# First stage of a transformer kernel: loop replaced by straight code, a ring of eight PSUM banks, and scatters spread over the turn

**Trace summary.** One profiled execution on the slowest core, in us unless ns is written; L12 is line 12 of the kernel. 1 busy time (PEld: TensorE's weight loads), 2 busy tenths in 40 slices (PEclk: granted clock), 3 DMA queues, 4 the chain that ended last, 5 costly groups with the idle time before them and its releaser, 6 DMA issues.

```text
span 1482.3 us, 42350 instructions
## 1 busy us (share of the span) xinstructions
PE 1313.4 (89%) x16184; PEld 1144.7 (77%) x16185; DVE 1022.0 (69%) x2459; ACT 746.2 (50%) x1400; POOL 545.6 (37%) x576
## 2 busy tenths in 40 slices
PE   4789888989249999997599999999999999999977
PEld 3677667767239999996378888888888888888866
DVE  2677878786346555552387877878778778787773
ACT  1333433442125555553266665667566666666642
POOL 1125656556611122224724434344343344431000
PEclk9899999999759999998799999999999999999998
DMA  2001111152142222223100011100111001110000
GB/s 68 22 27 53 53 37 53 55 149 71 39 121 72 74 78 78 77 68 81 41 22 20 26 31 32 30 20 27 31 34 27 27 20 31 34 28 13 3 9 16
DMA packets 90329, 66.59 MB, mean 45 GB/s; under 512 B 24816, under 2 KB 81136, under 8 KB 90192
## 3 DMA queue, kind: packets, MB, share of 16 engines
q1 hardware_dynamic: 78592, 38.51, 9.3%
q0 software_dynamic: 11600, 26.10, 5.7%
HBM read 40.73 MB, written 23.86 MB: 44 GB/s over the span
## 4 chain that ended last, share of the span: by engine, by line
PE 47%; POOL 2%; DVE 2%; issue 1%; ACT 1%; DMA 0%; DVEq 0%; POOLq 0%; ACTq 0%
PE c_ps_w L83 21%; PE c_ps_w L1235 8%; PE c_ps_s L1201 5%; PE c_ps_w L1224 4%; PE c_ps_w L1252 4%; PE c_ps_w L1210 3%; PE c_ps_w L1154 2%; POOL c_back L1083 1%; DVE c_shifted L1532 0%; DVE c_shifted L1529 0%; DVE c_r_max L1531 0%; POOL k_X L1093 0%; DMA c_back<-sorted_y,k_y_row_of 0%; POOL c_back L1092 0%; ACT c_o_t L1384 0%
## 5 line engine op out<-in xcount | busy, mean ns | idle before, releaser
L1104 POOL TENSOR_TENSOR c_rstd<-c_var,c_minus_half 128x1 f32<-128x1 f32 x64 | 35.8, 560 | 445.1 <-DVE c_var L1512 445.1
L1083 POOL DMA_INDIRECT c_back<-sorted_y,k_y_row_of x128 | 136.1, 1063 | 37.3 <-issue 32.8
L91 POOL DMA_INDIRECT sorted_x<-f_XN,f_slot_of x128 | 131.5, 1027 | 38.3 <-issue 35.6
L1235 PEld LDWEIGHTS c_ps_w<-c_wo,c_o_t 128*128 128x128 f32 x1024 | 124.5, 196 | 23.7 <-ACT c_o_t L1384 20.4
L1235 PE MATMUL c_ps_w<-c_wo,c_o_t 128*128 128x128 f32 x1024 | 129.4, 281 | 14.1 <-ACT c_o_t L1384 10.5
L876 PE MATMUL d_ps_y<-e_w_all,d_h_t 128*128 x1136 | 138.6, 275 | 0.0
L876 PEld LDWEIGHTS d_ps_y<-e_w_all,d_h_t 128*128 128x128 f32 x1136 | 133.4, 192 | 0.1
L761 POOL DMA_DIRECT2D sorted_y<-d_y_rows x71 | 50.8, 715 | 220.4 <-DVE d_y_rows L792 216.1
L1356 ACT ACTIVATE c_q_t<-c_ps_w 128x512 f32<-128x512 f32 x128 | 74.8, 602 | 93.7 <-PE c_ps_w L83 92.4
L830 ACT ACTIVATE d_h_t<-d_ps_h,d_biases 128x256 f32<-128x256 f32 x284 | 111.9, 476 | 4.8 <-PE d_ps_h L83 4.6
L1529 DVE TENSOR_TENSOR c_shifted<-c_ps_s,c_mask 128x1024 f32<-128x1024 f32 x64 | 78.4, 1225 | 50.2 <-PE c_ps_s L1201 49.1
(11 more groups left out here) (240 smaller groups left out, 3608.5 us busy)
## 6 DMA issues: line engine op xcount, KB each, us to landing
d_x_rows<-sorted_x SPq DMA_DIRECT2D x71, 128.0 KB, 2.0
sorted_y<-d_y_rows POOLq DMA_DIRECT2D x71, 128.0 KB, 2.2
k_X<-in_x SPq DMA_DIRECT2D x16, 256.0 KB, 3.1
a_q_rows<-in_ctx SPq DMA_DIRECT2D x16, 256.0 KB, 3.5
c_ctx_rows<-in_ctx SPq DMA_DIRECT2D x16, 256.0 KB, 2.8
out<-k_X SPq DMA_DIRECT2D x16, 256.0 KB, 2.4
sorted_x<-f_XN,f_slot_of POOLq DMA_INDIRECT x128
e_w_all<-in_L_ffn_w SPq DMA_DIRECT2D x1, 2048.0 KB
```

The costliest lines, as they stand in the source:

```text
L91: pool.indirect_dma_start(out=sorted_x, out_offset=bass.IndirectOffsetOnAxis(ap=slot_of[:, choice, t:t + 1], axis=0), in_=XN2[:, t, :], in ...
L1083: pool.indirect_dma_start(out=back[:, choice, k, :], out_offset=None, in_=sorted_y, in_offset=bass.IndirectOffsetOnAxis(ap=y_row_of[:, cho ...
L1235: last = pe.matmul(w[:, 0:D], o_t[:, j, :], wo[:, j, :], start=(j == 0), stop=(j == J - 1))
```

**Starting point.**

- median of 3 runs: 1487.61 us (1484.45 to 1490.49)
- the profiled execution: 1483.95 us, span 1482.3 us
- busy, share of the span: TensorE 89%, VectorE 69%, ScalarE 50%, GpSimd 37%
- granted clock of TensorE, mean: 0.956 of full speed
- stage `phase_a`: from the start to about 398 us, TensorE's last matmul at 381.6 us
- first matmul of `phase_d`: at 426.7 us

**Reference program.**

```python
x = x + L0_xattn(layernorm(x), ctx)      # c = layernorm(x), q = ctx
#   s = (c @ w_c + b_c)[:, :, None] + (q @ w_q + b_q)[:, None, :] + einsum("bcd,bqd,d->bcq", c, q, w_cq) + b_cq
#   c2q = softmax(s, 2) @ q;  q2c = softmax(max(s, 2), 1) @ c
#   z = concat([c, c2q, c * c2q, c * q2c]) @ W_l.T + b_l
x = x + L0_ffn(layernorm(x))             # logits = xn @ gate_w + gate_b; top 2 of 8 experts
#   shared = gelu(xn @ ws1 + bs1) @ ws2 + bs2;  out = sum of 2 weighted experts + shared
x = x + L1_xattn(layernorm(x), ctx)      # 16 heads of 64
x = x + L1_ffn(layernorm(x))
```

**Modification.** The stage is written out without a loop, with 19 turns in each of which up to four groups (`a`, `b`, `c`, `d` = `t`, `t-1`, `t-2`, `t-3`) take part. All uses of PSUM are numbered in the order of TensorE (`filled`), use n takes bank n modulo 8, and TensorE waits for the reader of use n - 8. Order on every engine is new. TensorE marks each use in one semaphore, `full`, and the other engines wait for numbers of it. GpSimd's eight scatters are issued one by one between such marks, and those of the last group but one in the turn before the last. The first layer norm's normalisation (four operations per group) and `cw_t` go from VectorE to ScalarE, with a small operation on VectorE for the shift; the addition of `b_l` goes from VectorE to GpSimd; the second normalisation writes `XN2` directly, and GpSimd's copy is gone. The addition of the shared feed-forward comes in two halves. Rows of the context are loaded three groups ahead, not two. Matmuls and their shapes are the same. What is left out below is the body of the helpers, whose operations are those of before except as said.

```diff
...
-        ps_c, ps_q, ps_s, ps_c2q, ps_m, ps_z = (m.ps(n, [P, 512]) for n in ("ps_c", "ps_q", "ps_s", "ps_c2q", "ps_m", "ps_z"))
-        ps_a, ps_x = ps_c, ps_q
-        ps_h = [m.ps(f"ps_h{i}", [P, GW]) for i in range(2)]
...
+        ps_w = [m.ps(f"ps_w{i}", [P, 512]) for i in range(BANKS)]
...
+        TURNS = G + 3
+
+        def groups_of(t):
+            return tuple(g if 0 <= g < G else None for g in (t, t - 1, t - 2, t - 3))
...
+        def filled():
+            yield ("wl", 0)
+            for t in range(TURNS):
+                a, b, c, d = groups_of(t)
+                if a is not None:
+                    yield from (("ct", a), ("qt", a))
+                if c is not None:
+                    yield ("gate", c)
+                if d is not None:
+                    yield ("down", d, 0)
+                if a is not None:
+                    yield ("s", a)
+                if d is not None:
+                    yield ("down", d, 1)
+                if a is not None:
+                    yield ("mrow", a)
+                if b is not None:
+                    yield ("z", b)
+                if c is not None:
+                    yield ("sums", c)
+                if a is not None:
+                    yield from (("at", a), ("bcol", a))
+                if c is not None:
+                    yield from (("up", c, j) for j in range(SC // 2))
+                if a is not None:
+                    yield from (("c2q", a), ("q2c", a))
+                if c is not None:
+                    yield from (("up", c, j) for j in range(SC // 2, SC))
+                if b is not None:
+                    yield ("xt", b)
...
-            with sp.Fori(0, G // 2 - 1) as i:
-                for par in range(2):
-
-                    sp.wait_ge(c2q_psum, 2 * i + par + 1)
-                    load(2 * i + 2 + par, par)
+            for g in range(AHEAD, G):
+
+                sp.wait_ge(full, full_at("c2q", g - AHEAD))
+                load(g)
...
+            def root2(g):
+                pool.wait_ge(var2_ready, g + 1)
+                pool.tensor_tensor(rstd2[:], var2[:], minus_half[:], ALU.pow).then_inc(rstd2_ready, 1)
+
+            def offset_x(g):
+
+                pool.wait_ge(cnorm_ready, GT * (g + 1))
+                x_g = X[:, GT * g:GT * (g + 1), :]
+                pool.tensor_tensor(x_g, x_g, b_l[:].unsqueeze(1).to_broadcast([P, GT, D]), ALU.add).then_inc(x_offset, 1)
+
...
+            for t in range(TURNS):
+                a, b, c, d = groups_of(t)
+                if a is not None:
+                    offset_x(a)
+                if d is not None and d > 0:
+                    bias_x(d - 1)
+                if d is not None and d < G - 1:
+                    scatter(d, 0, 1)
+                    if a is not None:
+                        let_pass("s", a)
+                    scatter(d, 1, 2)
+                    if a is not None:
+                        let_pass("down", d, 1)
+                    scatter(d, 2, 3)
+                    if a is not None:
+                        let_pass("z", b)
+                    scatter(d, 3, 4)
+                if b is not None:
+                    root2(b)
+                if d is not None and d < G - 1:
+                    scatter(d, 4, 5)
+                    if a is not None:
+                        let_pass("c2q", a)
+                    scatter(d, 5, 6)
+                    if a is not None:
+                        let_pass("up", c, SC - 1)
+                    scatter(d, 6, 7)
+                if t + 2 < G:
+                    root1(t + 2)
+                if d is not None and d < G - 1:
+                    scatter(d, 7, 8)
+            bias_x(G - 1)
...
+            def normalise1(g):
+                if g >= 2:
+                    act.wait_ge(full, full_at("q2c", g - 2))
+                act.wait_ge(shift1_ready, g + 1)
+                for k in range(GT):
+                    act.activation(c_rows[g % 2][:, k, :], X[:, GT * g + k, :], ACT.Identity, bias=shift1[g % 2][:, k:k + 1],
+                                   scale=rstd1[g % 2][:, k:k + 1]).then_inc(cnorm_ready, 1)
...
+            def take_c_and_q(g):
+                if g >= 2:
+                    act.wait_ge(full, full_at("z", g - 2))
+                act.wait_ge(full, full_at("ct", g))
+                act.copy(c_t[g % 2][:], bank("ct", g)[:]).then_inc(ct_ready, 1)
+                if g >= 1:
+                    act.wait_ge(full, full_at("s", g - 1))
+                act.activation(cw_t[:], bank("ct", g)[:], ACT.Identity, bias=w_q[:, 0:1], scale=w_cq[:, 0:1]).then_inc(ct_ready, 1)
+                act.wait_ge(full, full_at("qt", g))
+                act.copy(q_t[:], bank("qt", g)[:]).then_inc(ct_ready, 1)
...
+            for t in range(TURNS):
+                a, b, c, d = groups_of(t)
+                if a is not None:
+                    take_c_and_q(a)
+                    exponentials(a)
+                    if a + 1 < G:
+                        normalise1(a + 1)
+                    take_a(a)
+                if c is not None:
+                    take_hidden(c, range(SC // 2))
+                if a is not None:
+                    take_c2q(a)
+                if c is not None:
+                    take_hidden(c, range(SC // 2, SC))
+                if b is not None:
+                    take_xn(b)
...
+            def norm_shift1(g):
+                dve.wait_ge(rstd1_ready, g + 1)
+                dve.scalar_tensor_tensor(shift1[g % 2][:], mv1[:, :, 0], -1.0, rstd1[g % 2][:], ALU.mult, ALU.mult).then_inc(shift1_ready, 1)
...
+            def normalise2(g):
+                dve.wait_ge(rstd2_ready, g + 1)
+                for k in range(GT):
+                    dve.tensor_scalar(XN2[:, GT * g + k, :], x_row(g, k), mv2[:, k, 0:1], rstd2[:, k:k + 1],
+                                      ALU.subtract, ALU.mult).then_inc(xnorm_ready, 1)
...
+            for t in range(TURNS):
+                a, b, c, d = groups_of(t)
+                if c is not None:
+                    logits(c)
+                    ranks(c)
+                if a is not None:
+                    shift_scores(a)
+                if t + 1 < G:
+                    norm_shift1(t + 1)
+                if d is not None:
+                    add_shared(d, 0)
+                if a is not None:
+                    shift_batches(a)
+                    attention_weights(a)
+                    batch_weights(a)
+                if d is not None:
+                    add_shared(d, 1)
+                if b is not None:
+                    add_z(b)
+                if a is not None:
+                    spread_batches(a)
+                if b is not None:
+                    statistics(b, mv2, var2, var2_ready)
+                if c is not None:
+                    slots(c)
+                if b is not None:
+                    normalise2(b)
+                if a is not None:
+                    weighted(a)
+                if t + 2 < G:
+                    statistics1(t + 2)
...
+            def begin(*name):
+                n = NUMBER[name]
+                assert n == state["uses"], (name, n, state["uses"])
+                state["uses"] += 1
+                if n >= BANKS:
+                    pe.wait_ge(*read_by(*USES[n - BANKS]))
+                return ps_w[n % BANKS]
...
```

More of the change, by code:

```diff
@@ L156, in phase_a @@
[L156 to L160, removed]
@@ new lines, in phase_a @@
+        w_loaded, shared_loaded, masks_set, zeros_set = m.sem("w_loaded"), m.sem("shared_loaded"), m.sem("masks_set"), m.sem("zeros_set")
+        loaded = [m.sem(f"loaded{i}") for i in range(AHEAD)]
+        full, wl_copied, order = m.sem("full"), m.sem("wl_copied"), m.sem("order")
+        var1_ready, rstd1_ready, shift1_ready, cnorm_ready = (m.sem(n) for n in ("var1_ready", "rstd1_ready", "shift1_ready", "cnorm_ready"))
+        var2_ready, rstd2_ready, xnorm_ready = m.sem("var2_ready"), m.sem("rstd2_ready"), m.sem("xnorm_ready")
@@ L212, in _ @@
             sp.wait_ge(cleared, 16 * (sorted_x.shape[0] // SLOTS - E * REGION))
[L215 to L227, removed]
         @block.gpsimd
@@ L260, in scatter @@
             def scatter(g, first, last):
-                pool.wait_ge(kept, g + 1)
+                pool.wait_ge(xnorm_ready, GT * (g + 1))
                 pool.wait_ge(slots_ready, g + 1)
                 scatter_rows(pool, XN2, slot_of, sorted_x, scattered, g, first, last)
-            pool.wait_ge(shared_loaded, 64)
[L267 to L288, removed]
@@ new lines, in exponentials, with take_a @@
+            def exponentials(g):
+                if g >= 1:
+                    act.wait_ge(a_ready, NB * g)
+                act.wait_ge(s_shifted, g + 1)
+                act.activation(weights[:], scores[:], ACT.Exp).then_inc(s_exp, 1)
+                if g >= 1:
+                    act.wait_ge(batt_ready, g)
+                act.wait_ge(b_shifted, g + 1)
```

(174 more changed lines are left out.)

370 lines of the change are left out of this document (125 added, 245 removed).

**Effect.** Run time went down by 2.6%.

The kernel after takes 1450.09 us (median, 1447.37 to 1452.8) against 1488.74 us before in the same session; the ratio is 0.9743 (95% interval 0.9728 to 0.9759), 38.7 us or 2.6% less. The next fence has the windows of the kernel after: its stage to TensorE's last matmul, the gap to the next stage, one turn at a lower granted clock, and the turn before it.

What follows compares the result with a forecast made beforehand. TensorE, the fullest engine, was taken to bound the first stage, the only one changed. From 1487.6 us, 40 of TensorE's idle time and 14 at the barrier were subtracted, giving 1434 us, range 1415 to 1460.

Steps and rivals of the forecast that it cites:

- TensorE bounds the stage, and its waits can be had: First stage: TensorE is fullest, 313.7 of 360.6 us busy; its waits for ScalarE's GELU and VectorE's normalised rows go.
- A turn of 18.6 us: First stage: a steady turn falls from 21.05 to 18.6 us; 13 full turns save about 2.4 us each, 32 us.
- The turn before: First stage of the kernel before: a steady turn lasts 21.05 us, of which TensorE needs 18.3 by its busy share.
- 40 us out of TensorE's 46.9 us of idle time: First stage: 32 us from 13 full turns and some 8 from the end turns, out of 46.9 us TensorE idled.
- The ends of the stage, 8 us: Turns at both ends of the first stage, also with idle time, save some 8 us.
- The barrier, 14 us: End of first stage: with scatters a turn earlier, GpSimd ends 2 to 3 us behind TensorE, giving about 14 us.
- Work moved off VectorE: First stage: VectorE loses the first normalisation, cw_t and one addition, needing perhaps 14 us a turn; ScalarE gains most.
- The way to a slower time: First stage: engines chained by one order and marks, turn 24 us, only the end's 14 back, 1512 us; slower chance 0.04.

**Why the prediction was right in its range and wrong in its steady turn.**

**The outcome and its main cause.** The kernel became 38.7 us faster (1488.74 to 1450.09 us; ratio 0.9743, 0.9728 to 0.9759). In the profiled executions, 36.0 us apart, 16.3 us come from twelve middle turns of the first stage (21.55 us in the mean before, 20.19 after), 13.3 us from the idle gap between TensorE's last matmul of the stage and the first of the next (18.55 to 5.21 us), and 4.7 us from the turns at its two ends. The cause of the first is that TensorE no longer waits for readers of its PSUM banks and for rows normalised just in time. A new wait took most of that back. An ordinary turn went from 21.05 to 20.19 us, and to 17.73 with the new wait taken out: the old waits were worth 3.3 us of a turn, and the new one cost 2.5. Of the gap, 8.6 of the 13.3 us are shown to come from the eight scatters that no longer follow TensorE's end.

**TensorE bounds the stage, and its waits can be had: right.** The waits for the GELU (12.8 us in 13 turns) and for the normalised rows of c (10.1 us) are gone, and with them a third that the forecast did not name, for ScalarE's copy of q (8.1 us). What a ring of eight banks gives over one of four was measured in a kernel without the new wait described below: with four banks it took 1439.4 us against 1420.0, and TensorE waited 1.2 us in each turn for VectorE's read of the routing sums. That is 19 us for the depth. Neither the old use of the banks by purpose nor the old order was put back in a run, so how the 3.3 us of a turn divide between the ring and the order is not shown.

**A turn of 18.6 us: wrong, this is the step that failed.** The turn is 20.19 us, so twelve turns gave 16.3 us, where 32 were forecast from 13. The forecast added up each engine's work and put VectorE at 14 us, ScalarE at 11 and GpSimd at 15, all under TensorE. The sums were near: a turn has 17.5 us of VectorE, of which 2.8 are time in which one operation was held, 10.5 of ScalarE and 12.7 of GpSimd. But the forecast took the engines' times as independent. They are not: GpSimd's two additions to X (1.28 and 1.27 us) start each turn beside VectorE's ranks, and VectorE's operation with two SBUF inputs that meets them takes 3.24 us in place of 0.42. The row maxima stand behind it, and TensorE waits 2.1 us for them. With the two additions issued later, while VectorE adds z and takes statistics, the turn was 17.73 us, below the 18.6 forecast, and the kernel took 1420.0 us. With one addition in place of two beside VectorE it took 1435.1 us, the held operation 2.15 us.

The Trainium skill, on its page "SBUF — State Buffer", section "Who interferes with whom", says that a VectorE instruction with two SBUF inputs contends with a GpSimd instruction that reads SBUF. The same page of the Trainium skill, section "SBUF: two separate sides", says that the one that starts first gets the shared ports for its whole length and the other blocks fully. The trace agrees that they contend and that the held one waits to the end: the held operation ends 0.3 us behind GpSimd's second addition. GpSimd's scatters, beside which the same operations take 0.42 us, do not hold it. Who started first is not shown. The record of the held operation begins 0.45 us ahead of the first addition's, yet it is the one held, and undisturbed it would have been over by then.

**The kernel before showed it already.** VectorE's four operations that write the normalised rows of c took 2.07 us beside GpSimd's addition of bs2, and the same four for the second normalisation 1.11 us. That difference stood in the mean durations of the two groups, and the prediction passed it over (80 to 300 us of the kernel before):

```profile
L342 DVE TENSOR_SCALAR a_c_rows<-k_X,a_mv,a_rstd 128x128 f32 x41 | 21.9, 592 | 6.5 <-POOL a_rstd L271 6.5
...
L342 DVE TENSOR_SCALAR a_xn_rows<-k_X,a_mv,a_rstd 128x128 f32 x40 | 11.2, 343 | 4.8 <-POOL a_rstd L283 4.8
```

With that addition issued earlier the kernel before took 1478.1 us, ratio 0.9926 (0.9903 to 0.9949).

**The turn before was also taken wrongly.** The forecast read 21.05 us from two neighbouring turns. Every third turn took 22.67 us, at a granted clock of 0.92 for the turn where the others have 1.00, and the first of the twelve 22.20 at 0.92, so the mean was 21.55. Here are one of each in the kernel before, by their windows:

```profile
127.80:150.44 22.64, 20.17 (x143) 16.75 (x143) 17.49 (x63) 8.67 (x13) 12.44 (x12) 0.92 0.15 47
106.70:127.80 21.10, 18.61 (x143) 15.18 (x143) 17.41 (x63) 8.67 (x13) 12.71 (x12) 1.00 0.16 51
```

The same matmuls take 1.6 us more in one of them. In such a turn a part runs at 1.2 GHz: in the one of the kernel after, the granted clock of the first 4.64 us is 0.63, and the first matmuls of z start 0.43 us apart and not 0.22. After the change one turn in twelve is like that, and in the run with the additions moved none. This worked for the change and hid part of the miss, which is luck: between ordinary turns the saving is 0.86 us, where 2.4 were forecast.

**40 us out of TensorE's 46.9 us of idle time: wrong.** The forecast took TensorE's busy time as fixed and all of the gain as idle time. The stretch to its last matmul became 21.2 us shorter, 9.4 us in idle time and 11.8 in busy time (313.7 to 301.8 us). An ordinary turn with its waits has 18.6 us of busy time before and 18.1 after, and 17.7 where the waits are gone.

**The ends of the stage, 8 us: 4.7 measured.** The sign was right, and the forecast gave no working for the 8.

**The barrier, 14 us: right in its size, 13.3 measured; its reason holds for 8.6.** With every group's scatters put one turn later, the gap ahead of the next stage went from 5.2 to 13.8 us and the kernel from 1450.1 to 1458.1 us, and not to the 18.55 us of before. The rest comes from GpSimd being earlier in its work than before, for a reason not tested. GpSimd ended 4.3 us behind TensorE, where 2 to 3 were forecast.

**Work moved off VectorE: not what helped.** With the first normalisation back on VectorE, in the kernel with the additions moved, the turn stayed at 17.73 us and the time at 1417.0 us. b_l moved to GpSimd cost 15 us where it stood. The move of cw_t was not tested. **The marks between scatters: worth nothing.** Without them the kernel took 1448.9 us, ratio 0.9735 against 0.9743.

**The way to a slower time** was a chain between engines, from their one order and the marks, that stretches the turn to 24 us. It did not come: the turn is 20.19 us, and the marks cost nothing. A tie between engines did take back 2.5 us of each turn, but it was the exclusion above, which the forecast did not name. The time, 1450 us, lay within 1415 to 1460 and 16 us over the 1434 forecast. The range, 45 us wide, held the miss of the turn, but nothing in it stood for this mechanism.

**What to carry to other kernels.**

Before summing engines' busy times, compare the mean durations of equal operations in the trace. Where one is longer beside another engine's work (592 against 343 ns here), suspect that the engines exclude each other and test it by moving that work. GpSimd's additions in SBUF cost nothing here where VectorE read PSUM or took statistics. Give a reader's bank enough uses before it is needed again, and take the mean turn over many turns, as one at a lower clock can recur every third. At a barrier look for the engine that ends last and move its work a turn forward, whatever its share of the busy time.

**What the runs showed of the hardware that was not expected.**

- Two GpSimd additions back to back, 1.28 and 1.27 us, held one VectorE operation of 0.42 us for 3.24 us: it did not get in between them.
- TensorE's clock fell in some turns of the runs with longer waits, but more waiting did not always mean a lower clock. With about 3.4 us of waits in a turn of 21.8 (2.2 for the maxima and 1.2 for the routing sums, four banks), seven turns of twelve were the long ones of about 23.4 us, and the mean clock of nine turns was 0.95. With 1.2 us of waits in 19.2, and with none in 17.7, it was 1.00 over ten turns. But the kernel before with its addition of bs2 moved forward waited less than without that edit (21.8 against 31.3 us between 60 and 340 us), and six of its twelve turns were long where four were. What decides it is not shown.
- A wait costs more than its record: 2.1 us recorded, 2.46 us of the turn (20.19 to 17.73). The rest is in TensorE's busy time, 18.06 us in a turn with the wait and 17.70 without.
